# Reciprocals of softmax sums as powers on GpSimd in a fused attention and FFN kernel

**Profiler page.** The page is one execution under the profiler, slowest core; times in us unless marked ns, Lnnn a source line. Parts: engine busy times, 40 slices in busy tenths (PEclk is TensorE's granted clock), DMA queues, the critical chain, the costliest instruction groups (busy, mean ns, idle before and its releaser), DMA issues.

```text
span 1401.6 us, 32162 instructions
## 1 busy us (share of the span) xinstructions
PE 1368.6 (98%) x13350; PEld 468.3 (33%) x13350; DVE 1328.5 (95%) x1396; ACT 1238.4 (88%) x2244; POOL 141.5 (10%) x351
## 2 busy tenths in 40 slices
PE   6999999999999999999999999999999999999999
PEld 4656643222222222222222222222222222222244
DVE  6898999999999999999999999999999999999934
ACT  5564638999999999999999999999999999999965
POOL 2101034000000000000000000000222200002200
PEclk8999999999999999999999999999999999999999
DMA  6012000000010000001000101011121100012122
GB/s 238 27 39 64 31 18 2 32 33 33 33 33 33 32 33 33 33 33 33 33 33 32 33 32 35 29 35 37 57 65 57 50 32 33 32 35 62 40 106 81
DMA packets 33916, 61.75 MB, mean 44 GB/s; under 512 B 11392, under 2 KB 16928, under 8 KB 33514
## 3 DMA queue, kind: packets, MB, share of 16 engines
q1 hardware_dynamic: 33194, 58.04, 12.3%
q10 hardware_dynamic: 576, 1.65, 0.3%
HBM read 41.29 MB, written 16.77 MB: 41 GB/s over the span
## 4 chain that ended last, share of the span: by engine, by line
DVE 70%; PE 23%; DMA 3%; issue 2%; ACT 1%; POOL 0%; SPq 0%; ACTq 0%; DVEq 0%; POOLq 0%
DVE part_max L883 67%; PE ps L385 6%; PE ps L1187 3%; PE ps L399 3%; PE ps L1104 3%; PE ps L358 3%; PE ps L1124 2%; PE ps L476 1%; DMA rows<-in_rows 1%; PE ps L457 1%; ACT w L1081 1%; DMA max_rows<-max_split 1%; DMA w_ternary<-o_recip 0%; PE ps L446 0%; PE ps L486 0%
## 5 line engine op out<-in xcount | busy, mean ns | idle before, releaser
L1081 ACT ACTIVATE w<-ps 128x512 f32<-128x512 f32 x2048 | 1111.2, 595 | 68.8 <-PE ps L446 19.5
L883 DVE TENSOR_REDUCE part_max<-ps 128x1 f32<-128x1024 f32 x1024 | 1161.1, 1212 | 3.9 <-PE ps L358 3.6
L385 PE MATMUL ps<-w,v_ones 128*32 128x256 f32 (+1 forms) x7688 | 627.1, 398 | 0.7 <-DVE resid L804 0.3
L399 PE MATMUL ps<-qry,key 50*128 50x512 f16 x1984 | 398.6, 386 | 8.0 <-ACT w L1081 6.9
L358 PE MATMUL ps<-qry,key 48*128 48x512 f16 x2048 | 393.9, 380 | 4.9 <-DVE part_max L883 4.7
L385 PEld LDWEIGHTS ps<-w,v_ones 128*32 128x32 f32 x7688 | 151.4, 108 | 313.2 <-issue 160.1
L399 PEld LDWEIGHTS ps<-qry,key 50*128 50x128 f16 x1984 | 98.1, 92 | 430.2 <-ACT w L1081 411.4
L358 PEld LDWEIGHTS ps<-qry,key 48*128 48x128 f16 x2048 | 100.0, 93 | 81.8 <-DVE part_max L883 15.7
L675 POOL COPY v_ones<-v_all 128x128 f32<-128x128 f32 x64 | 18.7, 293 | 749.1 <-PE ps L385 749.1
L1048 ACT ACTIVATE q_split<-q_by_factor,sigma_bq 128x512 f16<-128x512 f32 x16 | 11.1, 719 | 63.3 <-DVE q_by_factor L785 62.9
L1187 PE MATMUL ps<-x,w_ternary 128*128 128x512 f16 x256 | 62.1, 381 | 1.6 <-ACT hidden L1052 1.6
(11 more groups left out here) (151 smaller groups left out, 486.9 us busy)
## 6 DMA issues: line engine op xcount, KB each, us to landing
key<-q_parts SPq DMA_DIRECT2D x62, 128.0 KB
qry<-q_parts SPq DMA_DIRECT2D x62, 128.0 KB
o_heads<-o_evacuated SPq DMA_DIRECT2D x31, 256.0 KB, 9.7
key<-q_parts SPq DMA_DIRECT2D x66, 64.0 KB
qry<-q_parts SPq DMA_DIRECT2D x66, 64.0 KB
resid<-in_x SPq DMA_DIRECT2D x8, 512.0 KB, 13.9
q_parts<-q_split SPq DMA_DIRECT2D x16, 256.0 KB, 2.3
out<-resid SPq DMA_DIRECT2D x7, 512.0 KB, 2.9
```

The source lines that it names most:

```text
L385: mm = eng.matmul(pv[32 * c:32 * c + 2 * D, c0:c1], vst[:, kb, :], prob[kb % 2][:, c * BANK + c0:c * BANK + c1], start=(kb == 0), stop=(kb ...
L399: eng.matmul(ring_bank(v, i, False), key[v][r:r + KROWS, kb * P:(kb + 1) * P], qry[v][r:r + KROWS, c * BANK:(c + 1) * BANK], start=True, s ...
L883: dve.tensor_reduce(part_max[h % 2][:, blk, side:side + 1], pa[a % 2], AX.X, ALU.max).then_inc(s_r, 1)
L1081: act.activation(prob[kb % 2][:, c * BANK:(c + 1) * BANK], ring_bank(k, i, last), ACT.Exp, scale=exp_scale).then_inc(s_e, 1)
```

**Old kernel.**

| what | value |
|---|---|
| time, median of 3 | 1402.43 us |
| profiled execution, its time | 1403.4 us |
| its span | 1401.6 us |
| busy share: TensorE, VectorE, ScalarE, GpSimd | 98%, 95%, 88%, 10% |
| chain of waits: VectorE, TensorE | 70%, 23% |
| chain of waits: row maxima (L883) alone | 67% |
| waits of the row maxima in the whole run | 3.6 us on TensorE, 9 times |
| 820 to 860 us: TensorE, VectorE, ScalarE, GpSimd busy | 39.77, 40.00, 38.70, 3.10 us |
| 860 to 900 us, with the first reciprocal | 38.38, 40.00, 37.27, 1.84 us |
| 1160 to 1200 us, with the second reciprocal | 39.18, 40.00, 37.93, 1.84 us |
| granted TensorE clock in these stretches | 1.00 of full |

**Computes.**

```python
z = _layernorm(xn, ln1_g, ln1_b)
q, k, v = split(z @ w_in.T + b_in);  k = q
scores = einsum('nhld,nhsd->nhls', q, k) / sqrt(16)
attn = softmax(scores)                       # over 2048 keys
out = einsum('nhls,nhsd->nhld', attn, v)     # then @ w_out.T + b_out
h = gelu(einsum('bsd,fd->bsf', x, ternary(W1)) + b1)
ffn = einsum('bsf,df->bsd', h, ternary(W2)) + b2
```

**Patch.** The first two reciprocals (128x256 and 128x128) leave VectorE. GpSimd computes them as powers with exponent -1, against a constant tile of -1.0 that it sets at the start, in column pieces of 64: four pieces in heads 18 to 21 and two in heads 26 and 27. A piece stands behind the staging of the head's second half of values. The store of the first piece's reciprocals moves from head 19 to head 22 and that of the second from head 27 to head 28. The loads of the first four pairs of tiles move from heads 20 to 23 to heads 23 to 26 and their normalisation from heads 21 to 24 to heads 24 to 27. The last two pairs stay (loads in heads 28 and 29). The third reciprocal stays on VectorE. In the diff, H is 16, HC is 8, NH is 32 and NT0 is 8.

```diff
+        minus = sb("minus_one", [P, P // 2])
...
+        s_rp = sem("recip_pool")
...
-        NPC = 5
+        NPC = 6
+        RECIP_PARTS = [4, 2]
+        RECIP_AT = {H + 2 + n: (0, n) for n in range(4)}
+        RECIP_AT.update({H + HC + 2 + n: (1, n) for n in range(2)})
+        PIECE_OUT = {H + 6: 0, H + HC + 4: 1}
+        PAIR_IN = {H + 7 + j: j for j in range(NT0 // 2)}
+        PAIR_IN.update({H + HC + 4 + j: NT0 // 2 + j for j in range((NTILE - NT0) // 2)})
...
             def recip_out(n):
                 h0, h1 = pieces[n]
-                sp.wait_ge(s_rc, n + 1)
+                sp.wait_ge(s_rc if n == 2 else s_rp, 1 if n == 2 else sum(RECIP_PARTS[:n + 1]))
...
-            PAIR_AT = {H + 4 + j: j for j in range(NT0 // 2)}
-            PAIR_AT.update({H + HC + 4 + j: NT0 // 2 + j for j in range((NTILE - NT0) // 2)})
...
-                if h - 2 in PIECE_AT:
-                    recip_out(PIECE_AT[h - 2])
-                if h in PAIR_AT:
-                    load_pair(PAIR_AT[h])
+                if h in PIECE_OUT:
+                    recip_out(PIECE_OUT[h])
+                if h in PAIR_IN:
+                    load_pair(PAIR_IN[h])
...
-            sets = [(expo[:, :, :], -0.5), (vst[:, :, :], 1.0), (unit[:, :], -1.0 / SHIFT), (max_split[:, :, :], 0.0),
+            sets = [(minus[:, :], -1.0), (expo[:, :, :], -0.5), (vst[:, :, :], 1.0), (unit[:, :], -1.0 / SHIFT), (max_split[:, :, :], 0.0),
...
-            PAIR_AT = {H + 5 + j: j for j in range(NT0 // 2)}
-            PAIR_AT.update({H + HC + 5 + j: NT0 // 2 + j for j in range((NTILE - NT0) // 2)})
+            def recip(n, part):
+                c0 = part * P // 2
+                pool.wait_ge(s_sl, 16 * (n + 1))
+                pool.tensor_tensor(rsum[n][:, c0:c0 + P // 2], sums[n][:, c0:c0 + P // 2], minus[0:shapes[n][0], :],
+                                   ALU.pow).then_inc(s_rp, 1)
+
             for h in range(1, NH):
                 pool.wait_ge(s_pv, NBLK * h - NBLK // 2)
                 stage(h, 0)
                 split_max(h)
                 pool.wait_ge(s_pv, NBLK * h)
                 stage(h, 1)
-                if h in PAIR_AT:
-                    normalise(PAIR_AT[h])
+                if h in RECIP_AT:
+                    recip(*RECIP_AT[h])
+                if h - 1 in PAIR_IN:
+                    normalise(PAIR_IN[h - 1])
...
-            def recip(n):
-                dve.wait_ge(s_sl, 16 * (n + 1))
-                dve.reciprocal(rsum[n], sums[n]).then_inc(s_rc, 1)
-
             for h in range(1, NH):
                 for a in range(STEPS * AHEAD if h == 1 else 0, NA):
                     max_step(h, a)
                     if h == 1 and a == STEPS * AHEAD + 1:
                         add_ffn(NG - 1, 0)
-                if h in (H + 3, H + HC + 3):
-                    recip(0 if h < H + HC else 1)
...
                 if n == 0:
-                    recip(2)
+                    dve.wait_ge(s_sl, 16 * 3)
+                    dve.reciprocal(rsum[2], sums[2]).then_inc(s_rc, 1)
```

**After the run.** The edit hardly moved the run time (-0.16%).

| what | before | after |
|---|---|---|
| time, median of 20 runs each | 1402.44 us | 1399.74 us |
| ratio of the times, 95% interval | | 0.9984 (0.9978 to 0.999) |
| profiled execution: its time, its span | 1403.4, 1401.6 us | 1398.18, 1396.4 us |
| busy: TensorE, VectorE, ScalarE, GpSimd | 1368.6, 1328.5, 1238.4, 141.5 us | 1369.0, 1325.8, 1238.5, 204.2 us |

The kernel is faster by 0.16%: 2.2 us by the ratio, 2.7 us by the medians. VectorE's busy time fell by 2.7 us and GpSimd's rose by 62.7 us. The two profiled executions differ by 5.2 us, more than the medians, and the traces say where.

What follows compares the result with a forecast made beforehand. The prediction took VectorE to set the pace, TensorE close behind. Taking off two reciprocals, 1.66 and 0.86 us, summed to 2.5 to 2.7 us less than 1402.44 us: 1399.8 us expected, between 1397.8 and 1402.0.

Steps and rivals of the forecast that it cites:

- The two terms: The two reciprocals leaving VectorE, between the first and last head: 1.66 us and 0.86 us saved net of overlap.
- The second term: The second reciprocal, 0.94 us on VectorE: predicted to cost 0.86 us, in the same proportion as the first.
- The lower sum of 2.0 us: What would remain of the gain if TensorE had no slack: two stretches have 1.4 and 0.6 us less matmul time.
- the end phase starts from the same state: At the end of the kernel: the last pairs are loaded in the same heads as before.
- GpSimd's price: Powers on GpSimd: at most 13.5 us per 64 columns, 19.6 us with a pair's normalisation, within 25.8 us free.
- 25.8 us up to the split of the maxima: GpSimd's free time from the staging copy at 904.78 to the next work that counts, due at 930.89.
- all this lies off the path: GpSimd's added work in the heads with powers fits its free time, so it was claimed not to lengthen the path.
- The feared way to a slower end: A power of some 30 us delays six heads by 4 to 10 us each: about 1435 us; chance of slower 0.08.
- VectorE sets the pace: Between first and last head VectorE is busy throughout every 40 us stretch; its row maxima are 67% of the chain.
- The step after it: Between first and last head, the end should gain nearly in full what VectorE sheds: 2.5 to 2.7 us.

**Why the prediction was right, and where it was off.**

**The main cause.** The kernel is faster because 2.40 us of VectorE's time in two heads no longer stop TensorE. The head with the first reciprocal went from 37.80 to 36.20 us and the one with the second from 37.00 to 36.20 us. With both reciprocals put back on VectorE and all transfers left in their new heads, these heads were 37.80 and 36.99 us again, and the kernel took 1401.95 us beside 1401.99 us for the kernel before.

**The gain and its size.** The forecast was 1399.8 us, 2.5 to 2.7 us less, and 1399.74 us was measured. By the ratio the gain is 2.2 us, with an interval of 1.4 to 3.1 us, and by the heads 2.40. That the forecast came within 0.1 us of the median is luck: runs of one kernel lie up to 4 us apart. The two terms were sized 1.66 and 0.86 us and measured 1.60 and 0.80. The sizes were distances between the starts of two VectorE instructions; the row maximum right behind the reciprocal is itself 0.05 us shorter than the others (1.16 against 1.21 us), and that was not counted. The second term was said to follow "in the same proportion", which would give 0.90 us; 0.86 us is 0.94 less the same overlap of 0.08 us. The lower sum of 2.0 us, from the matmul time missing in the two stretches, understated the loss.

**Transfers and tiles.** That moving them changes nothing was only implied by saying that the end phase starts from the same state. With the reciprocals back on VectorE and the moved transfers kept, the ratio to the kernel before was 1.0004 (0.9995 to 1.0013).

**GpSimd's price.** The estimate was at most 13.5 us per power; each took 10.57 us. Scaling 1.69 us for 8 columns up to 64 takes all of it as work per column; that a part of it is fixed is likely and not shown apart. With a pair of tiles to normalise behind it, a power and that work took 16.9 us, where 19.6 us was forecast. GpSimd then idled for only 1.11 us before the next staging, a duty that the forecast passed over when it counted 25.8 us up to the split of the maxima; its 19.6 us would have run about 1.6 us into that staging, and no run shows what this would cost. The forecast that all this lies off the path holds: with the powers left out the kernel took 1399.83 us, with them 1399.74 us. The feared way to a slower end, a power of some 30 us, did not occur. The Trainium skill ("SBUF — State Buffer", section "SBUF: two separate sides") says that GpSimd and VectorE share one pair of ports, which the two lock against each other only when VectorE runs a two-port mode or reads two SBUF inputs. The trace agrees so far: VectorE's maxima, which read PSUM, went on without a gap beside 10.57 us of power.

**"VectorE sets the pace".** The prediction took this from full 40 us stretches and from the row maxima's 67% of the chain of waits. The step was true and too strong. Once the reciprocals were gone, the chain was 90% TensorE, with undisturbed heads of 36.20 us as before. The step after it, that the end gains nearly in full what VectorE sheds, held for the two stalls and not for steady work. When every maximum was made 55 ns shorter, 1.8 us per head, a head went from 36.20 to 35.92 us and the kernel to 1389.31 us. VectorE leads by 0.28 us per head; then TensorE or ScalarE sets the time. A one-off instruction of 1.74 us cost 1.60 us all the same, because VectorE itself lost 1.61 us by it (1.74 less 0.08 of overlap and 0.05 of a shorter maximum) and, being full, had nowhere to win them back. What TensorE has to spare doesn't help there.

**The two profiled executions.** They differ by 5.2 us: the one of before was 1.0 us above its median, the one of after 1.6 us below. Of that difference, 1.83 us lie behind the last staging, where one store of outputs took 4.40 us until the next load in one and 2.38 us in the other. With the reciprocals put back that end stretch was 60.80 us, and the median was still that of before; in the kernel before with each reciprocal computed four times, its transfers untouched, it was 60.90 us. So single profiles overstate the gain here, and the medians of 20 runs are the better measure.

**What to carry to other kernels.**

An engine that is busy 100% of a stretch may be the slowest by a hair. A single stall put on it costs all that the engine loses by it (1.60 us in the head for 1.61 us), more if it is long enough for TensorE's clock to fall, and taking it off gains as much; making its steady work shorter gains only up to the next engine, here 0.28 us of 1.8. So decide first whether the change removes a stall or work of every round. The chain of waits doesn't tell two nearly equal engines apart: it went from 70% VectorE to 90% TensorE while the time changed by 0.2%.

A slow engine with long idle stretches may take such work at many times the price (10.57 us for a quarter of what cost 1.74 us) if what follows on it is due later than that. Cut it so that each piece fits between two duties, the small ones too (here 1.11 us were left), and read the distance of those duties off the timeline.

Find a repeating marker and difference it between two traces. 0.16% of a kernel can't be read from two spans that scatter by as much, but undisturbed heads repeat within about 0.01 us.

**What the runs showed of the hardware.**

**A longer stall costs the clock as well.** After an idle time of TensorE of 1.68 us (the first reciprocal of before) the granted clock stayed at 1.00. With four such reciprocals in a row TensorE idled for 6.75 us, and the clock was 0.50 in the stretches from 896 to 904 us and 0.73 in the next, that is 1.2 instead of 2.4 GHz for a time; a pair of pass A matmuls took 0.61 to 0.64 us against 0.38 to 0.39. The four cost 9.49 us in their head for 7.02 us on VectorE, one cost 1.60 us for 1.66. Four of the smaller reciprocals left TensorE idle for 3.55 us, and that was enough: 0.57 in the next 4 us, and 5.09 us in the head for 3.82 us on VectorE. The Trainium skill ("TensorE: Matmul & The Clock Gate", section "What's actually happening") says that the clock is let through at half or full rate by how busy TensorE has lately been, and the trace agrees: 0.50 and 1.00 are those two, and 0.57 and 0.73 are stretches with both.

**A full row is not a full engine.** VectorE's maxima last 1212 ns but start every 1131 ns (36.20 us / 32), so their records overlap by 81 ns. With the shorter ones, 1157 ns at a distance of mostly 1.11 us, the records still overlap and the busy time stays at 39.1 to 39.6 of 40 us, although VectorE waits there for TensorE. Of ends and gaps at this scale the busy share says nothing.

**Left open.** Two to four heads after the first reciprocal's, every kernel but the one with short maxima has a head, the kernel before two, that is 0.2 to 0.8 us longer than 36.20 (36.42 and 36.44 us before, 36.53 us after, 36.98 us with the reciprocals put back), some of it won back in the next. No run isolates its cause. It appears with and without the reciprocals and the powers.
